# Memory attention with its scores made keys first, and both keyed-by-softmax attentions divided from SBUF copies two heads later

**Trace summary.** One profiled execution on the slowest core, in us unless ns is written; L12 is line 12 of the kernel. 1 busy time (PEld: TensorE's weight loads), 2 busy tenths in 40 slices (PEclk: granted clock), 3 DMA queues, 4 the chain that ended last, 5 costly groups with the idle time before them and its releaser, 6 DMA issues. The chain is left out here.

```text
span 4428.8 us, 55552 instructions
## 1 busy us (share of the span) xinstructions
PE 3578.2 (81%) x16818; PEld 2073.3 (47%) x16818; DVE 2649.8 (60%) x7617; ACT 1444.5 (33%) x2746; POOL 351.8 (8%) x354
## 2 busy tenths in 40 slices
PE   5528889999999999999898978866769361899877
PEld 4325554544444454444466645543447241344354
DVE  3368878877887887555334331135455456999812
ACT  2203444444444444444334331013232134100023
POOL 1000000000000000000000001202000000345500
PEclk8569999999999999999879887977779675999968
DMA  0102343444344434444000020000000003100000
GB/s 7 53 10 70 100 99 84 101 89 93 86 100 93 87 82 102 100 111 94 19 20 22 20 85 0 1 4 1 13 19 0 2 0 74 24 0 0 0 7 6
DMA packets 140954, 207.89 MB, mean 47 GB/s; under 512 B 35104, under 2 KB 119657, under 8 KB 135469
## 3 DMA queue, kind: packets, MB, share of 16 engines
q1 hardware_dynamic: 140717, 205.03, 19.4%
HBM read 115.66 MB, written 10.03 MB: 28 GB/s over the span
## 5 line engine op out<-in xcount | busy, mean ns | idle before, releaser
L1191 PE MATMUL psum<-pk_W,pk_kv 128*128 128x512 f32 (+1 forms) x2560 | 1203.9, 552 | 10.0 <-issue 9.8
L1422 DVE SCALAR_TENSOR_TENSOR pk_W<-psum,pk_E 128x512 f32<-128x512 f32 (+1 forms) x1280 | 810.7, 633 | 440.3 <-ACT pk_E L1289 407.3
L1289 ACT ACTIVATE pk_E<-psum 128x512 f32<-128x512 f32 (+1 forms) x1280 | 709.1, 555 | 1004.7 <-PE psum L1181 1002.8
L1191 PEld LDWEIGHTS psum<-pk_W,pk_kv 128*128 128x128 f32 x2560 | 465.4, 191 | 173.7 <-issue 27.0
L1180 PE MATMUL psum<-pk_stack,pk_spread 128*128 128x512 bf16 (+1 forms) x1280 | 462.0, 361 | 90.3 <-DVE pk_W L1422 54.2
L2706 PE MATMUL psum<-tree_w,tree_x 128*128 128x512 bf16 x1728 | 383.4, 380 | 110.9 <-PEq L120 90.5
L1181 PE MATMUL psum<-pk_stack,pk_spread 128*128 128x512 bf16 (+1 forms) x1280 | 459.3, 359 | 0.0
L1180 PEld LDWEIGHTS psum<-pk_stack,pk_spread 128*128 128x128 bf16 x1280 | 125.1, 98 | 445.0 <-DVE pk_W L1422 349.5
L2706 PEld LDWEIGHTS psum<-tree_w,tree_x 128*128 (+1 forms) x1728 | 168.2, 99 | 312.5 <-issue 121.8
L2777 DVE COPY_PREDICATED leaf_acc<-leaf_path,psum 128x512 f32<-128x512 uint32 x468 | 310.2, 728 | 5.3 <-PE psum L2706 2.7
L1181 PEld LDWEIGHTS psum<-pk_stack,pk_spread 128*128 128x128 bf16 x1280 | 125.7, 98 | 241.9 <-issue 232.1
(11 more groups left out here) (534 smaller groups left out, 4770.2 us busy)
## 6 DMA issues: line engine op xcount, KB each, us to landing
pk_kv<-in_kv SPq DMA_DIRECT2D x40, 2048.0 KB, 8.1
pk_stack<-pk_parts SPq DMA_DIRECT2D x768, 64.0 KB, 2.5
pk_stack<-pk_marks SPq DMA_DIRECT2D x256, 64.0 KB, 2.6
peer_kv<-peer_kept SPq DMA_DIRECT2D x32, 288.0 KB, 2.8
peer_kept<-pk_made SPq DMA_DIRECT2D x32, 256.0 KB, 2.1
tree_weights_x<-in_tree_w SPq DMA_DIRECT2D x32, 256.0 KB, 4.5
pk_stack<-pk_parts SPq DMA_DIRECT2D x192, 32.0 KB, 2.0
dft_cos<-in_cos SPq DMA_DIRECT2D x1, 2596.5 KB
```

The source lines that it names most:

```text
L1191: nc.tensor.matmul(ps[:, 4, 0:N], kv[:, k % 2, c, :], W[:, n % 3, 0:N], start=(c == 0), stop=(c == CHUNKS - 1)).then_inc(acc_done, 1)
L1289: nc.scalar.activation(E[:, n % 2, 0:width(k)], ps[:, 2 + n % 2, 0:width(k)], ACT.Exp).then_inc(e_made, 1)
L1422: nc.vector.scalar_tensor_tensor(W[:, n % 3, 0:width(k)], ps[:, n % 2, 0:width(k)], TOP + 0.5, E[:, n % 2, 0:width(k)], ALU.is_gt, ALU.mul ...
```

**Old kernel.**

| | us |
|---|---|
| median of 3 runs | 4419.82 (4418.15, 4419.82, 4446.55) |
| the profiled execution | 4430.5 |
| its span from first to last instruction | 4428.8 |
| PE busy in it | 3578.2 (81%) |
| DVE busy | 2649.8 (60%) |
| ACT busy | 1444.5 (33%) |
| mean granted PE clock | 0.881 |

**Reference program.**

```python
q = (x @ Wq).reshape(b, n, HEADS, DIM) * DIM ** (-0.5)
# k, v: 16 weighted rows of keys_table and values_table for each token and head
sim = jnp.einsum('bihd,bjhd->bhij', q, k)
sim = jnp.where(causal, sim, neg)
attn = jax.nn.softmax(sim, axis=-1)
out = jnp.einsum('bhij,bjhd->bhid', attn, v)
return out.transpose(0, 2, 1, 3).reshape(b, n, HEADS * DIM) @ Wo
```

**Modification.** Memory attention gets a stage of its own, `memory_attention_stage`, built like the rotary one: scores once queries first for the peaks and once keys first, both in fp32, with the negated peak in two bf16 pieces added by a product with bf16 ones, and the mask by a product with a bf16 identity. The probabilities are not turned any more. Queries are made for two heads at once, four heads of keys and values are buffered instead of two, and outputs come out channels first, so that the projection needs no transposes. Value tiles are 128 columns wide, half values and half ones; odd and even heads swap the halves. ScalarE copies outputs and sums of each head from PSUM to SBUF (`draw`); VectorE's `norm` of head n-2 stands among the peaks of head n+1. In the rotary attention ScalarE draws a whole sequence, TensorE's next `weigh` waits for `drawn` instead of `normed`, and `norm` moves from the end of a head into the peaks of the next one. The helper functions `causal_masks`, `turned_scores` and `weighed_parts` move up in the file, and `turned_scores` gets the optional shift; `CausalAttention` and `RetrievedAttention` go. The core of the diff:

```diff
+def memory_attention_stage(nc, core, w_q, w_o, kept):
...
+                for n in range(heads):
+                    b, h = divmod(n, HEADS)
+                    if n >= 4:
+                        sp.wait_ge(st_made, 3 * (n - 3))
+                    sp.dma_start(kv[:, n % 4, :], kept[h, :, b * SEQ:(b + 1) * SEQ]).then_inc(fetched[n % 4], 16)
...
+                causal_masks(nc, pool, steps, mask, turned_mask)
+                pool.sem_inc(masks_set, 1)
+                nc.gpsimd.memset(ones16[:, :], 1.0).then_inc(pad_set, 1)
+                nc.gpsimd.memset(qT[:, :, :], 0.0).then_inc(pad_set, 1)
+                nc.gpsimd.memset(peaks[:, :, :], 0.0).then_inc(pad_set, 1)
+                nc.gpsimd.memset(pieces[:, :, :, :], 0.0).then_inc(pad_set, 1)
+                nc.gpsimd.memset(v[:, :, :, :], 1.0).then_inc(pad_set, 1)
+                nc.gpsimd.memset(oT[:, :, :, :], 0.0).then_inc(pad_set, 1)
...
+                def weigh(n, some):
+                    parts = weighed_parts(v[:, n % 4, :, :], pT[:, n % 2, :, :])
+                    for i in some:
+                        pe.wait_ge(exped, 3 * n + (1, 2, 3, 3, 2)[i])
+                        if i == 0:
+                            pe.wait_ge(v_copied, 2 * (n + 1))
+                            if n:
+                                pe.wait_ge(drawn, 2 * n)
+                        cols, lhsT, rhs = parts[i]
+                        last = nc.tensor.matmul(ps[:, 1, cols], lhsT, rhs, start=(i == 0), stop=(i == 4))
+                        if i == 4:
+                            pe.wait_ge(q_copied, 4 * min((n + 1) // 2 + 2, heads // 2))
+                            last = nc.tensor.matmul(ps[:, 2, 0:LEAD], v[0:LEAD, n % 4, 0, :], pT[0:LEAD, n % 2, 1, 0:LEAD],
+                                                    start=True, stop=True)
+                            last.then_inc(weighed, 1)
...
+                for n in range(heads):
+                    more = n + 1 < heads
+                    if n:
+                        weigh(n - 1, (0,))
+                    if more:
+                        score(n + 1, 0)
+                    turn_peaks(n)
+                    if n:
+                        weigh(n - 1, (1,))
+                    if more:
+                        score(n + 1, 1)
+                        score(n + 1, 2)
+                    score_turned(n)
+                    if n % 2 == 0 and n + 2 < heads:
+                        make_q(n // 2 + 1)
+                    if n % HEADS == 3 and n >= HEADS:
+                        project(n // HEADS - 1, n + 2)
+                    if more:
+                        score(n + 1, 3)
+                    if n:
+                        weigh(n - 1, (2, 3, 4))
+                    if more:
+                        score(n + 1, 4)
+                    if n + 2 < heads:
+                        if n % HEADS == 3 and n >= HEADS:
+                            pe.wait_ge(added, n // HEADS)
+                        turn_v(n + 2)
+                weigh(heads - 1, (0, 1, 2, 3, 4))
+                project(B - 1, heads)
...
+                def draw(n):
+                    act.wait_ge(weighed, n + 1)
+                    if n >= 2:
+                        act.wait_ge(normed, 2 * (n - 1))
+                    nc.scalar.activation(raw[:, n % 2, LEAD:SEQ], ps[:, 1, :], ACT.Copy).then_inc(drawn, 1)
+                    nc.scalar.activation(raw[:, n % 2, 0:LEAD], ps[:, 2, 0:LEAD], ACT.Copy).then_inc(drawn, 1)
...
+                    if n % 2 == 0 and n + 2 < heads:
+                        copy_q(n // 2 + 1)
+                    if n:
+                        draw(n - 1)
+                    if n + 2 < heads:
+                        copy_v(n + 2)
...
+                    nc.vector.reciprocal(inverse[out, :], raw[sums, n % 2, :]).then_inc(inverted, 1)
+                    dve.wait_ge(inverted, n + 1)
+                    nc.vector.tensor_tensor(to[:, LEAD:SEQ], raw[out, n % 2, LEAD:SEQ], inverse[out, LEAD:SEQ], ALU.mult).then_inc(normed, 1)
+                    nc.vector.tensor_tensor(to[:, 0:LEAD], raw[out, n % 2, 0:LEAD], inverse[out, 0:LEAD], ALU.mult).then_inc(normed, 1)
...
+                    copy_peaks(n)
+                    if more:
+                        for j in range(1, CH):
+                            peak(n + 1, j)
+                            if j == 2 and n >= 2:
+                                norm(n - 2)
+                        piece(n + 1)
+                    if n % HEADS == 3 and n >= HEADS:
+                        add(n // HEADS - 1)
+                norm(heads - 3)
+                norm(heads - 2)
+                norm(heads - 1)
+                add(B - 1)
...
 def rotary_attention_stage(nc, core, q_parts, k_parts, qkv, yT):
...
                             if h == 0 and b:
-                                pe.wait_ge(normed, 2 * b)
+                                pe.wait_ge(drawn, 2 * b)
...
+                def draw(b):
+                    act.wait_ge(weighed, Q_HEADS * (b + 1))
+                    if b:
+                        act.wait_ge(normed, 2 * b)
+                    nc.scalar.activation(drawn_main[:, :], ps[:, 1, :], ACT.Copy).then_inc(drawn, 1)
+                    nc.scalar.activation(drawn_leads[:, :, :], ps[:, 2, LEADS:BANK].rearrange("p (h n) -> p h n", h=Q_HEADS), ACT.Copy
+                                         ).then_inc(drawn, 1)
...
+                    if n and n % Q_HEADS == 0:
+                        draw(n // Q_HEADS - 1)
+                draw(B - 1)
...
                             peak(n + 1, j)
+                            if j == 2 and n > Q_HEADS and n % Q_HEADS == 1:
+                                norm(n // Q_HEADS - 1)
                         piece(n + 1)
-                    if n and n % Q_HEADS == 0:
-                        norm(n // Q_HEADS - 1)
                 norm(B - 1)
```

More of the change, by code:

```diff
@@ new lines, with causal_masks @@
+LEAD = SEQ - BANK
+TOKEN_ROWS = [min(P, SEQ - P * c) for c in range(CH)]
+def causal_masks(nc, pool, steps, mask, turned_mask):
+    steps.do(nc.gpsimd.memset(mask[:, :], 0.0))
+    steps.do(nc.gpsimd.affine_select(out=mask[:, :], in_=mask[:, :], compare_op=ALU.is_ge, fill=NEG,
+                                     base=PAD - P, pattern=[[-1, 2 * PAD - P]], channel_multiplier=1))
+    twin, corner = turned_mask[:, 0:LEAD], turned_mask[:, LEAD:LEAD + P]
+    steps.do(nc.gpsimd.memset(turned_mask[:, :], 0.0))
+    steps.do(nc.gpsimd.affine_select(out=corner, in_=corner, compare_op=ALU.is_ge, fill=NEG,
+                                     base=0, pattern=[[1, P]], channel_multiplier=-1))
+    steps.do(nc.gpsimd.affine_select(out=twin, in_=twin, compare_op=ALU.is_ge, fill=NEG,
+                                     base=0, pattern=[[1, LEAD]], channel_multiplier=-1))
+    steps.do(nc.gpsimd.affine_select(out=twin, in_=twin, compare_op=ALU.is_ge, fill=0.0,
+                                     base=LEAD - 1, pattern=[[0, LEAD]], channel_multiplier=-1))
+    steps.do(nc.gpsimd.affine_select(out=twin, in_=twin, compare_op=ALU.is_ge, fill=NEG,
+                                     base=LEAD, pattern=[[1, LEAD]], channel_multiplier=-1))
@@ new lines, in turned_scores, with scores, masked @@
+def turned_scores(bank_of, k, q, mask16, ident16, ones16=None, shift=None):
+    a, b, c = bank_of
+    def scores(to, keys, queries):
+        yield to, k[:, keys], q[:, queries], True, False
+        if shift is not None:
+            yield to, ones16[:, 0:to.shape[0]], shift[:, queries], False, False
+    def masked(to, at, n):
+        yield to, ident16[:, :], mask16[:, at:at + n], False, True
+    tri = lambda bank, at: masked(bank[:, at:at + P], LEAD, P)
+    return (
+        [*scores(a[:, :], slice(0, P), slice(LEAD, SEQ)), *masked(a[:, 0:P - LEAD], LEAD + LEAD, P - LEAD)],
+        [*scores(b[0:LEAD, 0:LEAD], slice(0, LEAD), slice(0, LEAD)), *scores(b[LEAD:P, 0:LEAD], slice(BANK, SEQ), slice(BANK, SEQ)),
+         *masked(b[:, 0:LEAD], 0, LEAD), *scores(b[:, LEAD:BANK], slice(P, 2 * P), slice(P, SEQ)), *tri(b, LEAD)],
+        [*scores(c[:, 0:SEQ - 2 * P], slice(2 * P, 3 * P), slice(2 * P, SEQ)), *tri(c, 0),
+         *scores(c[:, SEQ - 2 * P:BANK], slice(3 * P, 4 * P), slice(3 * P, SEQ)), *tri(c, SEQ - 2 * P)])
@@ L1536 @@
+        memory_attention_stage(nc, core, w_q, w_o, kept)
 CHANNELS = 3 * D
@@ L1543 @@
 FREQ_ROWS = [min(P, FREQ - P * k) for k in range(FCH)]
-TOKEN_ROWS = [min(P, SEQ - P * c) for c in range(CH)]
 def root_stage(nc, core, name, x, sq, stat, scale, eps, ones=None):
```

566 lines of the change are left out of this document (202 added, 364 removed).

**After the run.** The edit saved 0.56% of the run time.

The kernel after takes 4401.02 us in the median of seven runs (4395.92 to 4405.73), the one before 4427.52 in seven runs beside them (4418.15 to 4446.55). The ratio is 0.9944, with a 95% interval of 0.993 to 0.9959: 0.56% less, where the prediction had 0.5%. The profiled execution of after took 4401.02 us, its span is 4399.3; before they were 4430.5 and 4428.8.

The account below looks back on a forecast made before the run. Memory attention was taken as bound by TensorE, partly at the lower clock. Memory attention -10 us and rotary attention -12 sum to -22, taking the median from 4419.8 to 4398 us; own range 4380 to 4420, 0.8 of cases 4358 to 4455.

Parts of the forecast that it names:

- the 1.18 us wait: Old memory attention: TensorE waited 1.18 us for an exponential, among small transposes and 64-column products, ahead of a clock fall.
- from there to the first round with weighing: Start of new memory attention: first two heads with nothing to hide behind, 14.7 us, then a round without weighing; 26 us.
- thirty rounds: Memory attention's steady heads: thirty at 12.7 us each, 381 us.
- the three costs that no row showed: New memory head: small fp32 weight loads 0.2 us, wait for ScalarE's copies 0.2, wait for query copies 0.1.
- The wait for `drawn`: TensorE waits for ScalarE's PSUM copies: 0.2 us per memory head; as rival the full 1.15, 30 us more, chance 0.13.
- that for the query copies: Memory attention, every second head: TensorE waits for query copies, 0 to 0.3 us on average, taken as 0.1.
- 1.8 us of cover: Memory attention: VectorE's peaks and division take 10.9 us of the 12.7 us round, leaving 1.8 before TensorE waits.
- late first score: Rotary attention: the division among one head's peaks makes the next first score 2.2 to 5 us late, taken as 3.
- The clock keeps falling: Rival: memory attention's mean clock stays 0.85, heads take 14.9 us, 69 us more, 4467 us, 1.1% slower; chance 0.12.
- the line of 4464: Whole kernel: time above which the outcome counts as slower by over 1%, given chance 0.13.
- The joints vanish: Rival: long fp32 products hide weight loads and draw, memory heads take 11.6 us, about 4359 us, 1.4% faster; chance 0.23.
- VectorE becomes the bound: Rival: memory attention's peaks and division outlast the round; at 14.2 us a head +46 us, 4444, 0.5% slower; chance 0.12.

Follow-up runs that it names:

- fill_product: Kernel before plus two unused fp32 products of 192 columns per head in memory attention's 1.18 us wait for an exponential; 4378.64 us, 0.9908 of before.
- two_reciprocals: Kernel after with each reciprocal of memory attention made a second time into a spare tile; 4484.22 us in one run.
- mem_only: Kernel after with the old rotary attention stage, so only memory attention is changed; 4412.75 us, 0.9976 of before.
- no_draw: Kernel after, but memory attention's VectorE divides straight from PSUM at each head's end and TensorE's next weighing waits for that; 4624.66 us in one run.
- fill_turns: Kernel before plus six unused fp32 transposes of 128 columns per head in memory attention's wait for an exponential; 4381.99 us, 0.9908 of before.
- rot_split: Kernel after with rotary attention's division in three pieces, one in each of three heads; 4383.82 us, 0.9909 of before.
- filled_split: Kernel before with two unused products in memory attention's wait, and after's rotary attention with division in three pieces and first weighing awaiting one copy; 4361.13 us, 0.9838.

**Why the prediction was right.**

**TensorE and its clock bound the old stage: right, and more so than the prediction used.** It named the 1.18 us wait and the small products as what stood ahead of a fall, and then built a new head. fill_product shows that the wait, filled, gives 58 us of the profiled execution's 470.7.

**The terms of the stage.** They are counted from the start of each round's first weighing product, as the prediction did.

| term | forecast | measured |
|---|---|---|
| TensorE's first product | 2158.3 | 2156.87, in a stage that began 1.0 earlier |
| from there to the first round with weighing | 26 | 27.6 |
| thirty rounds | 381 | 371.8 (12.4 each) |
| three projections | 18.6 | 17.2 (5.74 each) |
| a fall of the clock behind one of them | 0 | 1.7 |
| the last round | 9 | 8.6 |
| the end | 20 | 18.8 |

The measured terms end at 2602.5 where the forecast has 2612.9. What was mis-sized is the head, 12.7 against 12.4, and in it the three costs that no row showed, 0.5 in all. The wait for `drawn` (taken as 0.2) and that for the query copies (0.1) are nothing: the copies out of PSUM are done 0.24 us before they are needed, and TensorE is busy in 24.88 of 24.88 us. Without these two the sum gives 12.4. The bounds of both reached down to zero, and a value between the ends was chosen. The 0.2 for small weight loads is the third; it is what is left between 12.25 and 12.44, but no run shows that weight loads are its cause. In the projection the 40 products take 4.6, as forecast, and the wait for the addition 1.2 in place of 1.6.

**VectorE's chain: right.** The reciprocal took 3.75 us (3.8 forecast). The forecast had 1.8 us of cover; the trace shows 1.3 for the last peak, and two_reciprocals confirms that it is no more.

**Rotary attention: right in size.** It gave 10.8 us where 12 were forecast. The late first score is 3.06 us (3 forecast), the wait for the copies 0.89 (1.1), and the falls of the clock cost 1.6 to 2.1 a time where 1.4 stood in the sum.

**The sum.** Forecast -22 for the profiled execution, measured -29.5 for it and -26.5 between the medians of seven runs. The forecast took the profiled time of before as 10.7 above the median throughout. It did not see that the length of the very stage that is replaced changes with the falls of the clock from one execution to the next. That 4398 came within 3 us of 4401 is in part luck: the median that it started from (three runs) lies 7.7 below that of the seven, and the gain was taken 4.5 too small. The gain of 10 in memory attention is nearer to the 11 to 15 of mem_only's times than to the 19.5 of the traces.

**The rivals.** *The clock keeps falling* is out as forecast, but for a narrower reason than the prediction gave: the order of the new head holds the clock only while TensorE does not wait long in each round, as two_reciprocals and no_draw show. (Its 69 us at the old mean clock pass the line of 4464 only by 3, so it would have decided from nearly all of that share on, not from three quarters.) *The joints vanish* is half right: the waits vanished, but a head is 12.44 and not 11.6, for there are 12.25 us of rows in it. *VectorE becomes the bound* was 1.3 us away. *The wait for `drawn`* is there in rotary attention (0.9) and hidden in memory attention.

**The rule weighed against the trace.** The Trainium skill ("TensorE: Matmul & The Clock Gate", Part 4: PE-mode transpose) says of a transpose that "it doesn't count as PE-busy the same way" for the clock. fill_turns speaks against it here: six transposes in the wait lifted the clock of the stage from 0.85 to 0.95 and gave the same ratio, 0.9908, as two products. The measurement decides. Rotary's 28 us at 1.00 with 15 transposes a head, which the prediction took for agreement in part, do not bear the rule out either. The Trainium skill (the same page, "A second HAM failure mode: psum-queue depth-cycling") tells of a clock that swings because of short idle times between groups of products. This case's traces agree: waits of up to 1.2 us in each head went with 0.85 and 0.88, waits up to 2.5 with 0.90 in a stage that had 0.96 without them.

**What to carry to other kernels.**

Where the granted clock of a stage is below full, look for the wait that comes back in each round, and price the stage with that wait filled before it is rewritten: useless products in it gave 0.92% here (heads stayed at 11.61), the rewrite 0.56%. Where the clock falls now and then, one trace does not give a stage's length, and gains read from two traces need the times beside them. A long division among small steps should be cut into pieces that fit the idle time of a round, as in rot_split; put whole into one round it made TensorE 3 us late. An order that keeps TensorE busy has a margin, and it is worth reading it off the trace (here 0.24 us for the copies and 1.3 for VectorE): beyond it one pays twice, for the wait and for the clock, as two_reciprocals shows for VectorE.

**What the runs showed of the hardware that was not expected.**

- The old stage's length differs by 13 us between executions of the same instruction stream (470.8 us at 0.85, 457.4 at 0.88). The new stage, which runs at 1.00 but for its ends and one end of a sequence, repeats within 0.1 us in after, mem_only and rot_split.
- fp32 transposes of 128 columns kept the clock nearly as well as fp32 products (0.95 against 0.99 over the stage, and 0.97 in filled_split, where the products are the same and the clock fell behind one end of a sequence).
- In fill_product TensorE still waits up to 0.5 us in 28 heads, and the clock stays at 1.00; with up to 1.2 us in 32 heads it had 0.85 and 0.88.
